# A post-norm transformer layer with FP4 feed-forward: split operands in the output projection, low parts by TensorE and ScalarE and an order of their own for the units behind the last attention

### What is the reference?

```python
qkv = tokens @ qkv_w.T + qkv_b                        # q, k, v: 16 heads of 16
q, k = rotate(q), rotate(k);  q /= max(norm(q), EPS);  k /= max(norm(k), EPS)
attn = softmax(einsum('bhqd,bhkd->bhqk', q, k) * SCALE)
out  = einsum('bhqk,bhkd->bhqd', attn, v).reshape(...) @ out_w.T + out_b

def fp4_quant_dequant(x):                             # blocks of 16 along the last axis
    scale = maximum(max(abs(xb)) / 6.0, 1e-12)
    return GRID[searchsorted(MID, abs(xb / scale))] * sign(xb) * scale
fp4_linear(x, w) = fp4_quant_dequant(x) @ fp4_quant_dequant(w).T
ffn(x) = fp4_linear(silu(fp4_linear(x, w_gate)) * fp4_linear(x, w_up), w_down)

x = layernorm(x + out);  x = layernorm(x + ffn(x))
```

### Which lines change?

The output projection takes two-part operands (`wout_hi`, `wout_lo`, and `onT_hi` copied by GpSimd, `onT_lo` subtracted by VectorE) and three matmuls a chunk. The last, half-filled chunk of the hidden row, which was padded with zeros, holds its 64 columns twice, so that high and low part share one operand and the down projection has 17 matmuls in place of 18. One small multiplication of the quantization is folded into the next one. The weights' high parts are copied by VectorE and no more by ScalarE. The V bias is added earlier in the steps ahead of attention. In the attention units ahead of the first gate projection the scores and outputs interleave in halves.

From step 72 (`TAIL`) on TensorE, ScalarE, VectorE and GpSimd have an order of their own: gate and up use the free score banks by turns, the second part of the hidden transposes uses `pv`, a matmul with the negative identity subtracts the high part in PSUM, ScalarE copies the rest out as the low part, and the second layer norm is in the same step as the down projection, so that there is one step less.

```diff
-    STEPS = UNITS + C4
+    TAIL = UNITS + ATTN
+    STEPS = UNITS + C3
@@ shared
+        def gate_bank(t, i):
+            return (scores[:, i, 0, 0:HALF], scores[:, i, 1, 0:HALF]) if tail_unit(t, C2) else (BB[:, 0:HALF], BC[:, 0:HALF])
+        def hT_bank(t, part):
+            return pv if part == 1 and tail_unit(t, C3) else BA
@@ tensor
             def project_parts(out_, lhsT, rhs, cols, chunks, of):
                 for c in chunks:
-                    for l, w in ((0, 0), (1, 0), (0, 1)):
+                    for l, w in ((0, 0), (0, 1)) if c == IC - 1 else ((0, 0), (1, 0), (0, 1)):
...
             def transposes(out_, src, chunks, more=False):
                 for k, c in enumerate(chunks):
+                    if more:
+                        last = pe.matmul(out_[:, k * P:(k + 1) * P], src[:, c * P:(c + 1) * P], ident[:], start=k == 0,
+                                         stop=False, skip_group_check=True)
+                        continue
...
             def attention_projection(t):
-                wait(pe, "vec_c0", "onT", t)
+                wait(pe, "vec_c0", "lo", t)
...
-                for c in range(DC):
-                    last = pe.matmul(BB[:, 0:D], onT[:, c, :], wout[:, c, :], start=c == 0, stop=c == DC - 1)
-                last.then_inc(S["pe_c1"], 1)
+                project_parts(BB[:, 0:D], (onT_hi, onT_lo), (wout_hi, wout_lo), slice(0, D), range(DC), DC)\
+                    .then_inc(S["pe_c1"], 1)
...
+            def h_rest(t):
...
+                wait(pe, "act_hT", "a", t)
+                pe.matmul(first_half(BA), minus[:], hqT_hi[:, 0:4, :], start=False, stop=True, skip_group_check=True)\
+                  .then_inc(S["pe_hl"], 1)
+                wait(pe, "act_hT", "b", t)
+                pe.matmul(second_half(hT_bank(t, 1)), minus[:], hqT_hi[:, 4:IC, :], start=False, stop=True,
+                          skip_group_check=True).then_inc(S["pe_hl"], 1)
+            def x_rest(t):
...
+                wait(pe, "act_xqT", "hi", t)
+                pe.matmul(two_chunks(BB), minus[:], xqT_hi[:], start=False, stop=True, skip_group_check=True)\
+                  .then_inc(S["pe_xl"], 1)
...
+                if u >= TAIL:
+                    if ap is not None:
+                        output(ap, KB - 2)
+                        output(ap, KB - 1)
+                    gate(t2, 0)
+                    up(t2, 0)
+                    h_transposes(t3, None, 0)
+                    h_transposes(t3, None, 1)
+                    gate(t2, 1)
+                    up(t2, 1)
+                    h_rest(t3)
+                    down(t3, 0)
+                    down(t3, 1)
+                    down(t3, 2)
+                    attention_projection(t1)
+                    x_transposes(tq)
+                    x_rest(tq)
+                    continue
                 for m in range(KB // 2):
+                    if a is not None and u < C2:
+                        for j in (2 * m, 2 * m + 1):
+                            score(a, j, (0,))
+                            if j >= 2:
+                                output(a, j - 2)
+                            elif ap is not None:
+                                output(ap, KB - 2 + j)
+                            score(a, j, (1,))
...
@@ scalar
-            def weight_high(w):
...
+            def h_low(t):
...
+                act.activation(hqT_lo[:, 0:4, :], first_half(BA), ACT.Copy).then_inc(S["act_hl"], 1)
+                wait(act, "pe_hl", "b", k)
+                act.activation(hqT_lo[:, 4, :], rows[:, 0, :], ACT.Copy).then_inc(S["act_hl"], 1)
+                act.activation(hqT_hi[HP:P, 5, :], rows[HP:P, 1, :], ACT.Copy).then_inc(S["act_hl"], 1)
+            def xq_low(t):
...
+                act.activation(xqT_lo[:], two_chunks(BB), ACT.Copy).then_inc(S["act_xl"], 1)
...
+                if u >= TAIL:
+                    attention_sums(ap)
+                    tanh(t2, 0)
+                    h_high(t3, 0)
+                    h_high(t3, 1)
+                    steps_of(tq, x_v[:], x_e[:], "vec_xq", "act_xe")
+                    tanh(t2, 1)
+                    h_low(t3)
+                    steps_of(t2, h_v[:], h_e[:], "vec_hq", "act_he")
+                    xq_high(tq)
+                    xq_low(tq)
+                    continue
@@ vector
                     elif k == 3:
-                        op = dve.tensor_scalar(am[:, 0:nb], am[:, 0:nb], BELOW, None, ALU.mult)
-                    elif k == 4:
                         waits_v()
-                        op = dve.tensor_tensor(blocks(v[:, 0:n]), blocks(src), wide(am), ALU.mult)
+                        op = dve.scalar_tensor_tensor(blocks(v[:, 0:n]), blocks(src), BELOW, wide(am), ALU.mult,
+                                                      ALU.mult)
...
             def divide(t):
...
-                wait(dve, "pe_c1", "attn_out", t - 1)
-                dve.tensor_tensor(onT[:], oraw[:], osum[:], ALU.mult).then_inc(S["vec_c0"], 1)
+                dve.tensor_tensor(oraw[:], oraw[:], osum[:], ALU.mult).then_inc(S["vec_c0"], 1)
+            def attention_low(t):
...
+                wait(dve, "pool_c0", "hi", t)
                 wait(dve, "pe_c1", "attn_out", t - 1)
+                dve.tensor_tensor(onT_lo[:], oraw[:], onT_hi[:], ALU.subtract).then_inc(S["vec_c0"], 1)
...
                 if u < ATTN:
                     normalise(before)
+                    add_v_bias(tb)
                     rotate_sine(tb)
...
-                    add_v_bias(tb)
                     add_qk_bias(ta)
...
+                if u >= TAIL:
+                    if u == TAIL:
+                        ffn_residual(t4, 0, 1, 2)
+                    first_norm(tq)
+                    attention_low(t1)
+                    quantize_x1(tq, 0, 1, 2, 3)
+                    gated(t2, 0, 0)
+                    gated(t2, 0, 1)
+                    quantize_x1(tq, 4, 5, 6)
+                    gated(t2, 1, 0)
+                    gated(t2, 1, 1)
+                    quantize_h(t2, 0, 1, 2)
+                    invert_sums(a)
+                    quantize_h(t2, 3)
+                    if u == TAIL:
+                        second_norm(t4)
+                    ffn_residual(t3, 0, 1)
+                    attention_residual(t1, 0)
+                    ffn_residual(t3, 2)
+                    attention_residual(t1, 1)
+                    quantize_h(t2, 4)
+                    attention_residual(t1, 2)
+                    quantize_h(t2, 5, 6)
+                    second_norm(t3)
+                    divide(t0)
+                    continue
...
@@ gpsimd
+            def attention_high(t):
...
+                wait(pool, "vec_c0", "onT", t)
+                wait(pool, "pe_c1", "attn_out", t - 1)
+                pool.tensor_copy(onT_hi[:], oraw[:]).then_inc(S["pool_c0"], 1)
+            def repeat_columns(t):
...
+                wait(pool, "vec_hq", "out", t)
+                pool.tensor_copy(h[:, t % 2, I:IC * P], h[:, t % 2, I - HP:I]).then_inc(S["pool_hc"], 1)
...
+                repeat_columns(item(u, C3))
                 if u > ATTN and tb is not None:
                     rotate_cosine(pool, tb)
...
                 bias_x(tx)
+                attention_high(item(u, C0))
```

More of the change, by code:

```diff
@@ L135, in attention_and_fp4_ffn, with tail_unit, wait_hidden_low, wait_x_low @@
         BA, BB, BC = bank
+        def tail_unit(t, lag):
+            return t is not None and t + lag >= TAIL
+        def wait_hidden_low(eng, step, t):
+            if tail_unit(t, C3):
+                wait(eng, "act_hl", step, t - (TAIL - C3))
+            else:
+                wait(eng, "vec_hT", step, t)
+        def wait_x_low(eng, t):
+            if tail_unit(t, CQ):
+                wait(eng, "act_xl", "lo", t - (TAIL - CQ))
+            else:
+                wait(eng, "vec_xqT", "lo", t)
+        def gate_bank(t, i):
+            return (scores[:, i, 0, 0:HALF], scores[:, i, 1, 0:HALF]) if tail_unit(t, C2) else (BB[:, 0:HALF], BC[:, 0:HALF])
+        def hT_bank(t, part):
+            return pv if part == 1 and tail_unit(t, C3) else BA
         oS = nc.dram_tensor("attn_outT", [TOKENS // SEQ * H * 2 * HD, SEQ], F32).ap()
         rS = nc.dram_tensor("inverse_sums", [TOKENS // SEQ * H, SEQ], F32).ap()
-        QUANT = ["reduce", "scale", "inverse", "below", "v", "t", "r", "out"]
+        QUANT = ["reduce", "scale", "inverse", "v", "t", "r", "out"]
         ORDER = {
@@ L328, in _ @@
                 if t is not None:
-                    wait(sp, "vec_c0", "onT", t - 1)
+                    wait(sp, "vec_c0", "lo", t - 1)
                     if t % QT == 0:
@@ L356, in _, with score @@
             pe.wait_ge(su_vec, 3)
-            def score(a, j):
+            def score(a, j, parts=(0, 1)):
                 k_pair = a // KB % 2 * PAIRS + a % GROUPS * 2
@@ L366, in score @@
                     pe.wait_ge(*kT_landed(a + j))
-                for p in range(2):
+                for p in parts:
```

(99 more changed lines are left out.)

134 lines of the change are left out of this document (89 added, 45 removed).

### What did one profiled run look like?

One profiled execution on the slowest core, in us unless ns is written; L12 is line 12 of the kernel. 1 busy time (PEld: TensorE's weight loads), 2 busy tenths in 40 slices (PEclk: granted clock), 3 DMA queues, 4 the chain that ended last, 5 costly groups with the idle time before them and its releaser, 6 DMA issues.

```text
span 1642.6 us, 30116 instructions
## 1 busy us (share of the span) xinstructions
PE 1509.6 (92%) x10402; PEld 810.8 (49%) x10402; DVE 1199.4 (73%) x2778; ACT 1322.7 (81%) x1758; POOL 884.9 (54%) x679
## 2 busy tenths in 40 slices
PE   3477789999999999999999999999999999999765
PEld 2322224555555555555555555555555555555665
DVE  4565467777777777777777777877778777666886
ACT  1178879988899888998889998898988899999321
POOL 5645546666566665666656666666665664111210
PEclk9989989999999999999999999999999999999887
DMA  3312232222222222222222222222222221111100
GB/s 99 67 43 59 62 69 63 56 65 69 66 72 56 63 69 65 73 60 59 69 66 72 55 63 69 66 72 61 58 69 66 72 58 54 40 40 39 52 23 13
DMA packets 235239, 99.22 MB, mean 60 GB/s; under 512 B 158544, under 2 KB 226256, under 8 KB 235088
## 3 DMA queue, kind: packets, MB, share of 16 engines
q1 hardware_dynamic: 234656, 96.45, 22.8%
q10 hardware_dynamic: 432, 0.85, 0.2%
HBM read 38.01 MB, written 25.69 MB: 39 GB/s over the span
## 4 chain that ended last, share of the span: by engine, by line
PE 81%; DVE 6%; ACT 6%; issue 4%; DMA 1%; SPq 1%; POOL 0%; DVEq 0%; POOLq 0%; ACTq 0%
PE bank L395 34%; PE pv L387 25%; PE scores L372 15%; ACT prob L558 4%; PE bank L401 4%; PE bank L462 3%; DMA osum<-inverse_sums 1%; ACT qk L584 1%; DVE qk L229 1%; DVE h_v L706 1%; DVE h_am L697 1%; DVE h_v L711 0%; DMA prob<-in_qkv_wT 0%; DVE h_v L709 0%; ACT h_e L606 0%
## 5 line engine op out<-in xcount | busy, mean ns | idle before, releaser
L558 ACT ACTIVATE prob<-scores 128x1024 f32<-128x1024 f32 x1024 | 994.7, 1029 | 91.9 <-PE scores L372 90.5
L387 PE MATMUL pv<-prob,vbuf 128*32 128x512 f32 x4096 | 500.1, 606 | 0.0
L1012 POOL TENSOR_TENSOR rnorm<-ssqc,mhalf 128x32 f32<-128x32 f32 x64 | 363.8, 5684 | 5.4
L372 PE MATMUL scores<-qT,kT 64*128 64x512 f16 x2048 | 328.9, 385 | 38.1 <-ACT prob L558 36.4
L1026 POOL TENSOR_TENSOR ve<-mv,epsb 128x1 f32<-128x1 f32 x128 | 68.4, 534 | 439.1 <-DVE mv L810 374.9
L372 PEld LDWEIGHTS scores<-qT,kT 64*128 64x128 f16 x2048 | 80.3, 93 | 346.7 <-ACT prob L558 258.0
L387 PEld LDWEIGHTS pv<-prob,vbuf 128*32 128x32 f32 x4096 | 107.8, 110 | 260.1 <-issue 259.9
L229 POOL TENSOR_TENSOR qk<-rot_c,qk 128x512 f16<-128x512 f32 x112 | 131.6, 1197 | 178.1 <-ACT qk L584 178.1
L395 PE MATMUL bank<-wgu_hi,xqT_hi 128*128 128x352 f32 x512 | 193.1, 377 | 18.4 <-DVE xqT_lo L832 18.4
L395 PE MATMUL bank<-wgu_hi,xqT_lo 128*128 128x352 f32 x512 | 168.8, 330 | 0.0
L395 PE MATMUL bank<-wgu_lo,xqT_hi 128*128 128x352 f32 x512 | 168.0, 328 | 0.0
(11 more groups left out here) (84 smaller groups left out, 2673.9 us busy)
## 6 DMA issues: line engine op xcount, KB each, us to landing
attn_outT<-osb SPq DMA_DIRECT2D x64, 256.0 KB, 2.0
xT_s<-in_xT SPq DMA_DIRECT2D x64, 128.0 KB, 2.2
oraw<-attn_outT SPq DMA_DIRECT2D x128, 64.0 KB
osum<-inverse_sums SPq DMA_DIRECT2D x128, 64.0 KB
xb<-in_x SPq DMA_DIRECT2D x64, 128.0 KB, 2.5
out<-y SPq DMA_DIRECT2D x64, 128.0 KB, 1.9
h<-in_gate_up_w SPq DMA_DIRECT2D x11, 128.0 KB, 2.1
kT<-qk SPq DMA_TRANSPOSE x64, 3.2
```

What stands on the lines that cost most here:

```text
L372: last = pe.matmul(scores[:, p, ab, :], kT[rows, k_pair + p, j * P:(j + 1) * P], qT[rows, q_pair + p, :], start=True, stop=True, tile_posi ...
L387: last = pe.matmul(pv[r:r + 2 * HD, :], values, prob[:, (a * KB + j) % 3, hh, :], start=j == 0, stop=j == KB - 1, tile_position=(0, r))
L558: act.activation(prob[:, (a * KB + j) % 3, 2 * p:2 * p + 2, :], scores[:, p, :, :], ACT.Exp, scale=SM_SCALE).then_inc(S["act_exp"], 1)
L1012: pool.tensor_tensor(rnorm[:, t % 2, :], ssqc[:], mhalf[:].broadcast_to([P, 2 * H]), ALU.pow)\
```

### How fast was the old version?

| | |
|---|---|
| time, median of 3 (lowest to highest) | 1645.63 us (1645.13 to 1648.1) |
| the profiled execution: time, span | 1644.34 us, 1642.6 us |
| granted TensorE clock, mean | 0.98 |
| TensorE matmul busy | 1509.6 us, 92% |
| ScalarE busy | 1322.7 us, 81% |
| VectorE busy | 1199.4 us, 73% |
| GpSimd busy | 884.9 us, 54% |
| chain that ended last, by engine | PE 81%, DVE 6%, ACT 6% |

### Did it help?

Run time went down by 2.6%.

The changed kernel takes 1602.76 us (median of 4, 1601.58 to 1604.56) against 1645.38 us: a ratio of 0.9739, 95% interval 0.9722 to 0.9756, or 42.6 us less. Its profiled execution took 1603.49 us with a span of 1601.7 us.

What follows compares the result with a forecast made beforehand. Limits differ by stretch: no engine full ahead of attention, ScalarE busy in the first attention units, TensorE nearly full in steady ones, VectorE loaded at the end. 18 + 8 + 14 + 14 = 54 us gives 1592, discounted to 1597; range 1568 to 1632.

Steps and rivals of the forecast that it cites:

- Ahead of attention: Steps before attention: moving the V bias to the front saves some 2 us in each of eight units, about 18 us.
- The first attention units: Units without feed-forward work: interleaving and weight copies off ScalarE recover half its gap, about 8 us over seven units.
- The steady units: TensorE nearly full: cheaper output projection and one down pass fewer save 0.25 us a unit, 14 us over 57 units.
- a loop of ScalarE: Steady units: ScalarE's loop swallows some of the saving, a small discount from 1592 to 1597 us.
- Behind the last attention: Final stretch: taking the low parts from VectorE, about 1.5 us a unit, and dropping the last step give 14 us.
- The rival: Steady units: GpSimd's new high copies delay rotation and VectorE's normalisation, 1.2 us a unit, 1660 us; chance of slower 0.09.

### Why was the prediction right, and where its terms were off?

The main cause of the gain, 19.2 of the 42.6 us, is one line: VectorE adds the V bias early in the steps ahead of attention, and so empties the bank that the next QKV projection of TensorE needs. With this line alone moved back, the changed kernel took 1621.97 us in place of 1602.76. The step there falls from 10.15 to 7.03 us. The forecast of 1597 us came within 6 us partly by luck: of its four terms only the first had the right size, and two were about twice what was measured. A unit below is one step of the pipeline, for one tile of 128 tokens.

- **Ahead of attention: 18 us forecast, 19.0 measured.** The forecast took the wait for the V bias, 31.8 us of TensorE's idle time, and supposed that about 2 us of it would go in each of eight steps. The mechanism was right; six steps lost 3.1 us each and one 1.35 us, since of 4.82 us of waiting for the V bias 1.67 us are left, now for the low part of the tokens.
- **The first attention units: 8 us forecast, 3.8 measured, and not by the first cause named.** Interleaving scores and outputs by halves, and taking the weight copies off ScalarE, were to fill ScalarE's gap. Without the interleaving the kernel took the same 1602.63 us. The V bias is not the cause either: with it late again these units took 177.0 us, with it early 179.4. The weight copies fit, but were not tried alone: two of 0.40 us each are gone from ScalarE, and the second and third unit last 19.7 us in place of 20.55. Part of the loss in these units was another wait: with VectorE's division put one step later and GpSimd's addition to x behind its rotation (and one copy moved from GpSimd to VectorE) they became another 7.3 us shorter.
- **The steady units: 14 us forecast, 10.8 measured (9.7 and 1.1), by two errors that partly cancel.** TensorE's saving was set at 0.25 us a unit, 0.13 at the output projection and 0.12 at the down projection. A short unit is 0.53 us shorter, and its parts are others. The down projection gives 0.11. The split of the output projection saves nothing there (0.71 us up to the QKV projection, against 0.68 in plain fp32), but the matmuls behind it become shorter, and with both a unit gains 0.15 (22.23 us against 22.38 in plain fp32). The largest part was not in the forecast: before, it took 1.05 us from the output projection to the QKV projection, 0.37 more than in plain fp32 after the change, since the QKV projection waited for the second hidden low part, which VectorE now makes earlier in its step. VectorE ended it at 714.63 + 0.42 = 715.05 us, and the projection began at 715.20. Kept in all 47 units, 0.53 us would be 25 us.

```profile
714.63 0.42 DVE L866 TENSOR_TENSOR hqT_lo<-bank,hqT_hi 128x256 fp32r<-128x256 f32 x1
...
715.20 0.47 PE L395 MATMUL bank<-wqkv_hi,xT_hi 128*128 128x512 f32 x1
```

  But the mean fell by 0.21 us only. The forecast took 5 us off for a loop of ScalarE; what took the saving back was another. Right under TensorE's limit lies a loop from unit to unit: GpSimd's low parts of q and k, the DMA transposes that wait for them, the loads queued behind these, VectorE's division and GpSimd's addition that wait for the loads, and GpSimd's next rotation. The waits for the two loads grew from 18.7 and 8.8 to 40.7 and 35.8 us. With the division and the addition moved so that neither holds up the rotation (and the high copy on VectorE), the mean unit fell from 22.56 to 22.31 us, no unit was over 22.9 us, and the kernel took 1583.67 us; with that copy alone it took 1599.47 us. A late rotation also stretches instructions of VectorE (last section): its busy time over the 47 units was 823.2 us before, 858.2 after the change, and 831.7 with the loop cut, though a copy had been added to it. How much of the long units is waiting and how much such stretching no run separates.
- **Behind the last attention: 14 us forecast, 7.3 measured.** The term was sized by TensorE's waits for low parts, 18.4 and 7.5 us, though VectorE sets the pace there. VectorE's work fell from 89.50 to 83.65 us, 5.9 of the 7.3 us: the low parts went, but the subtraction for the output projection came, which the sum had left out for this stretch, and the first norm grew from 0.47 to 0.76 us. The other 1.4 us are less idle time of VectorE; the mean granted TensorE clock rose from 0.83 to 0.91 here, and its part in them was not separated. Moving the low parts off VectorE was still right: put back on it, they made the kernel 14.7 us longer. The new order with the low parts on VectorE, in the places tried, is no gain: the stretch then lasts 124.9 us, more than the 114.7 us of the kernel before.

VectorE's rows of that stretch, before and then after, show what went and what came (busy, mean ns):

```profile
L862 DVE TENSOR_TENSOR hqT_lo<-bank,hqT_hi 128x512 fp32r<-128x512 f32 x8 | 5.5, 692 | 3.4 <-ACT hqT_hi L621 3.4
...
L866 DVE TENSOR_TENSOR hqT_lo<-bank,hqT_hi 128x256 fp32r<-128x256 f32 x8 | 3.3, 418 | 1.2 <-ACT hqT_hi L624 1.2
...
L832 DVE TENSOR_TENSOR xqT_lo<-bank,xqT_hi 128x256 fp32r<-128x256 f32 x6 | 2.5, 419 | 0.0
...
L817 DVE TENSOR_SCALAR x<-x,mv,rs 128x256 f32<-128x256 f32 x5 | 2.4, 470 | 0.1
```

```profile
L949 DVE TENSOR_SCALAR x<-x,mv,rs 128x256 f32<-128x256 f32 x5 | 3.8, 764 | 0.1
...
L924 DVE TENSOR_TENSOR onT_lo<-oraw,onT_hi 128x256 fp32r<-128x256 f32 x5 | 2.1, 423 | 1.2 <-POOL onT_hi L1201 1.2
```

The rival, that GpSimd's new copies would delay its rotation and lengthen each unit by 1.2 us, named the right engine but not the right trigger or size: 10 of 47 units lasted over 22.9 us, the mean of all rose by about 0.3 us over the short ones, and in plain fp32, where the high copy is gone, 11 units still did. The other new copy on GpSimd, the repeated columns of the hidden row, stayed there in every run, so its part is open.

### What carries over to other kernels?

Size a term by the engine that sets the pace of its stretch: idle time of another engine says who waits, not what is to be had. When units that had all one length become uneven after a saving, suspect a second limit just below the first: look for waits that grew, follow them from unit to unit, and cut the loop where an engine waits for a load that it could take later. An operation that empties a shared bank belongs as early in its engine's order as its input allows.

### What did the runs show of the hardware?

An instruction of VectorE can be stretched by a running one of GpSimd, and the trace counts the time as VectorE's own. In the changed kernel the first norm takes 0.40 us at one place and 0.83 at another; the subtraction `onT_lo` 0.42 or 1.51. Each long one starts inside GpSimd's rotation and ends 0.15 or 0.3 us after it (675.15 and 743.94 us).

```profile
673.87 1.28 POOL L268 TENSOR_TENSOR rot_c<-qk,cosb 128x512 f32<-128x512 f32 x1
674.47 0.83 DVE L949 TENSOR_SCALAR x<-x,mv,rs 128x256 f32<-128x256 f32 x1
...
742.40 0.40 DVE L949 TENSOR_SCALAR x<-x,mv,rs 128x256 f32<-128x256 f32 x1
742.59 1.35 POOL L268 TENSOR_TENSOR rot_c<-qk,cosb 128x512 f32<-128x512 f32 x1
742.72 1.51 DVE L924 TENSOR_TENSOR onT_lo<-oraw,onT_hi 128x256 fp32r<-128x256 f32 x1
```

The Trainium skill, "SBUF — State Buffer", section "Who interferes with whom", states that a VectorE instruction with two SBUF inputs contends with a GpSimd instruction that reads SBUF, that one in a two-port mode contends with GpSimd too, and that whoever issues first then has the shared ports for its whole instruction while the other blocks. The rows of the subtraction of two SBUF tiles agree with it; that the scaling runs in a two-port mode no run here shows. An addition with one input in PSUM, `h<-h,bank`, was never stretched: 0.51 to 0.52 us in all 78 cases between 420 and 1300 us.

Six fp32r matmuls are no faster here than two fp32 ones of four passes in all: in the units between 420 and 1300 us, 0.71 us from the first of the output projection to the QKV projection with the split, and 0.68 us in plain fp32. The 0.15 us that a short unit gains lie in the six matmuls of the QKV projection behind, which took 1.50 us up to the next scores in place of 1.68.
